# A reordered attention round with the next layer norm ahead, and expert merges placed inside the second output product

**Profile.** How to read it: one execution, slowest core, us unless ns; L and a number is a source line. 1 busy time by engine, 2 the same in 40 slices (tenths; PEclk the granted TensorE clock), 3 DMA queues, 4 the chain that set the end, 5 groups by cost and what they waited for, 6 DMA issues and landing times. The chain is left out here.

```text
span 1960.8 us, 29766 instructions
## 1 busy us (share of the span) xinstructions
PE 1767.4 (90%) x8898; PEld 916.3 (47%) x8898; DVE 1319.7 (67%) x3721; ACT 827.1 (42%) x2962; POOL 709.1 (36%) x903
## 2 busy tenths in 40 slices
PE   6889898989898989898989898989999877499997
PEld 3445555555555555555555545454545444133322
DVE  3657677777868687777777777777777655644443
ACT  1445454444545454545454545454545522122221
POOL 2444343343434334343433434343433320133332
PEclk9789999999999999999999999999999988699998
DMA  4000101010101010101010101010002243399983
GB/s 179 22 12 1 56 1 55 0 55 0 43 12 43 12 43 12 43 12 43 12 43 12 43 12 43 12 43 12 32 12 94 96 173 123 126 361 379 375 278 43
DMA packets 36515, 145.46 MB, mean 74 GB/s; under 512 B 3120, under 2 KB 3376, under 8 KB 32112
## 3 DMA queue, kind: packets, MB, share of 16 engines
q1 hardware_dynamic: 29296, 127.01, 16.8%
q0 software_dynamic: 7168, 17.83, 4.1%
HBM read 118.08 MB, written 26.76 MB: 74 GB/s over the span
## 5 line engine op out<-in xcount | busy, mean ns | idle before, releaser
L458 ACT ACTIVATE ex<-psum,low 128x128 f32<-128x128 f32 (+1 forms) x1024 | 416.6, 421 | 458.7 <-DVE low L663 458.7
L404 POOL TENSOR_SCALAR ex<-ex,rden 128x128 f32<-128x128 f32 (+1 forms) x512 | 404.9, 806 | 513.3 <-DVE cmul L672 513.3
L907 PE MATMUL psum<-wqkv_sb,xnT 128*128 128x512 f32 x768 | 355.8, 608 | 0.8 <-issue 0.8
L663 DVE TENSOR_REDUCE low<-psum 128x2 f32<-128x256 f32 (+1 forms) x512 | 259.6, 548 | 77.5 <-PE psum L937 77.5
L907 PE MATMUL psum<-wo_sb,oT 128*128 128x512 f32 x512 | 233.6, 611 | 33.8 <-ACT pexp L498 28.9
L907 PEld LDWEIGHTS psum<-wqkv_sb,xnT 128*128 128x128 f32 x768 | 140.6, 193 | 155.0 <-issue 155.0
L458 ACT ACTIVATION_READ_ACCUMULATOR ex<-psum,low 128x1 f32 x1024 | 211.2, 206 | 0.0
L681 DVE SCALAR_TENSOR_TENSOR diff<-ex,cmul 128x128 f32<-128x128 f32 (+1 forms) x512 | 189.4, 431 | 25.4 <-POOL ex L404 25.3
L383 POOL TENSOR_SCALAR ve<-mv 128x1 f32<-128x1 f32 x96 | 25.6, 267 | 441.3 <-DVE mv L628 441.3
L907 PEld LDWEIGHTS psum<-wo_sb,oT 128*128 128x128 f32 x512 | 97.8, 196 | 148.5 <-issue 142.7
L466 ACT COPY diffT<-psum 128x384 f32<-128x384 f32 x256 | 111.9, 500 | 127.0 <-PE psum L917 127.0
(11 more groups left out here) (169 smaller groups left out, 2529.7 us busy)
## 6 DMA issues: line engine op xcount, KB each, us to landing
w_slot<-wexp SPq DMA_DIRECT2D x32, 2304.0 KB, 11.4
table<-row SPq DMA_DIRECT2D x16, 576.0 KB, 2.8
xt<-x SPq DMA_DIRECT2D x16, 512.0 KB, 3.3
ct<-ctx SPq DMA_DIRECT2D x16, 512.0 KB, 3.2
x<-x SPq DMA_DIRECT2D x16, 512.0 KB, 3.2
out<-x SPq DMA_DIRECT2D x16, 512.0 KB, 2.7
wqkv_sb<-wqkv SPq DMA_DIRECT2D x3, 1024.0 KB, 8.8
wo_sb<-wo SPq DMA_DIRECT2D x1, 2048.0 KB, 15.0
```

Source lines behind the costliest of these rows:

```text
L404: ins = nc.gpsimd.tensor_scalar(ex[:, j % 2, 2 * h, s], ex[:, j % 2, 2 * h, s], rden[:, j % 2, k:k + 1], None, ALU.mult)
L458: ins = nc.scalar.activation(ex[:, j % 2, q, s], psum[:, q, s], ACT.Exp, bias=low[:, j % 2, k:k + 1], scale=-1.0, accum_out=den[:, j % 2, ...
L663: ins = vec.tensor_reduce(low[:, j % 2, at:at + 2], psum[:, 2 * h:2 * h + 2, t * P:P + 2 * t * P], AX.X, ALU.min)
L907: return nc.tensor.matmul(out_, lhsT, rhs, start=start, stop=stop)
```

**Starting point.**

| what | before |
|---|---|
| time, median of 3 (us) | 1957.85 (1955.16 to 1964.84) |
| time of the profiled execution (us) | 1962.56 |
| its span (us) | 1960.8 |
| TensorE busy | 1767.4 us, 90% |
| VectorE busy | 1319.7 us, 67% |
| ScalarE busy | 827.1 us, 42% |
| GpSimd busy | 709.1 us, 36% |
| mean granted TensorE clock | 0.966 |
| 700 to 800 us: TensorE, VectorE busy (us) | 94.26, 75.10 |
| 1700 to 1800 us: TensorE busy, DMA share | 90.17 us, 0.92 |
| 1800 to 1900 us: TensorE busy, DMA share | 91.72 us, 1.01 |

**Task.**

```python
x = x + attn(layernorm(x))                # q, k, v, RoPE, 16 heads of 2 x 32, 4 key heads
#   diff = softmax(q1 k1) - lam * softmax(q2 k2), causal; out = diff @ v
#   group norm of out over (tokens, head), times gn_w, plus gn_b; times 0.8; @ Wo
x = x + xattn(layernorm(x), ctx)          # features as tokens: 512 x 512 scores, softmax, times V
h = layernorm(x)
x = x + moe(h)
# moe: probs = softmax(h @ router_w.T); the top 8 of 64 experts; weights normed to 1;
#   each expert takes its first 64 tokens (the others are dropped):
#   y = (silu(xg @ w1.T) * (xg @ v1.T)) @ w2;  out[token] += y * weight
```

**Patch.** In the attention part the layer norm of a sequence (stage 1) moves from the first half of its round to the start of the second half of the round before, and the load of x one round ahead with it. The second normalisation of the row for the routing moves from the end of the round to the start of the next. The routing product goes ahead of the transposes of xn. In slots 7 to 9 TensorE's order of transposes, weighing and scores changes, and seven of eight `bn_aggr` are issued earlier. In the experts the odd pair of a quad is now merged from the lower half of the partitions into the upper one; both merges are issued inside the second output product of the next even pair, between its two matrix products, in place of one merge in each pair ahead of the transposes of the tokens. The diff is cut to its core.

```diff
-            if 1 in rd.stages and more:
-
-                sp.wait_ge(normed[0], TT * (r + 2))
-                alone(sp)
-                sp.dma_start(xt[:, :, :], rows_of(x, r + 2)).then_inc(x_in, 16)
             if 4 in rd.stages:
                 sp.wait_ge(row_in, r - 1)
                 alone(sp)
                 sp.dma_start(rows_of(table, r - 2), row[:, :, :]).then_inc(row_done, 16)
+            if 1 in rd.stages and more:
+
+                sp.wait_ge(normed[0], TT * (r + 3))
+                alone(sp)
+                sp.dma_start(xt[:, :, :], rows_of(x, r + 3)).then_inc(x_in, 16)
...
-                if s1:
+                if rd.key == -1:
                     root(0, r + 1, 0)
                     root(0, r + 1, 1)
                 if s2:
@@ -419,6 +423,10 @@
                 return
             if s3:
                 root(1, r - 1, 0)
+            if s1 and more:
+                root(0, r + 2, 0)
+                root(0, r + 2, 1)
+            if s3:
                 root(1, r - 1, 1)
             for s in range(2, UNITS):
...
@@ -538,11 +546,11 @@
                     halves(turns, "rT1", rT[:, 2:4, :])
                 if s3:
                     halves(sums, "vx0", vx[:, 0:2, :])
-                if s1:
-                    halves(turns, "xnT0", xnT[:, 0:2, :])
                 if s4:
                     route(0)
                     route(1)
+                if s1:
+                    halves(turns, "xnT0", xnT[:, 0:2, :])
                 unit(1)
...
@@ -561,11 +569,12 @@
             unit(6)
             if s1:
                 value(1)
+            if s3:
+                for q in range(2):
+                    halves(turns, f"pT{q}", prT[:, :, q * P:(q + 1) * P])
             if s2:
                 exponentials(UNITS - 1, 1)
             if s3:
-                for q in range(2):
-                    halves(turns, f"pT{q}", prT[:, :, q * P:(q + 1) * P])
                 halves(sums, "vx1", vx[:, 2:4, :])
             if s2:
                 turned(UNITS - 2)
...
                     emptied(dve, sums, f"h{t}")
-                    measure(1, TT + t, x1[:, t, :])
+                    measure(1, TT + t, x1[:, t, :], r - 1)
 
             last = s3 and not s1 and not s2
+
+            def normal_rows(b):
+
+                dve.wait_ge(x_in, b * 16 + 16)
+                for t in range(TT):
+                    measure(0, t, xt[:, t, :], b)
+                for t in range(TT):
+                    normalise(0, t, xt[:, t, :], xn[:, t, :], b)
 
             def first_half():
...
@@ -780,17 +799,17 @@
                 if s3:
                     ps, freed = filled(dve, sums, "gvar")
                     vec.tensor_scalar(gve[:, :], ps[:, 0:UNITS], EPS, None, ALU.add).then_inc(freed, 1)
+                if s4:
+                    if not isinstance(r, int) or r > 2:
+                        dve.wait_ge(row_done, (r - 2) * 16)
+                    for t in range(TT):
+                        normalise(1, TT + t, x1[:, t, :], row[:, t, 0:D], r - 2)
                 if s2:
                     lowest(1, 0)
-                if s1:
-                    dve.wait_ge(x_in, (r + 1) * 16 + 16)
-                    for t in range(TT):
-                        measure(0, t, xt[:, t, :])
+                if rd.key == -1:
+                    normal_rows(r + 1)
                 if s2:
                     reciprocals(0)
-                if s1:
-                    for t in range(TT):
-                        normalise(0, t, xt[:, t, :], xn[:, t, :])
                 if s3:
                     dve.wait_ge(groot, r)
                     after(3, vec.tensor_tensor(ga[:, :], grs[:, :], gnw[:, :], ALU.mult))
@@ -801,18 +820,18 @@
                     ins.then_inc(gdone, 1)
                 if s2:
                     lowest(1, 1)
-                if s1:
-                    halves(turns, "xnT1", xnT[:, 2:4, :])
                 if last:
                     residual(0)
                     residual(1)
                     for t in range(TT):
-                        normalise(1, t, x1[:, t, :], xn2[:, t, :])
+                        normalise(1, t, x1[:, t, :], xn2[:, t, :], r - 1)
                 if s4:
                     for t in range(TT):
                         ps, _ = filled(dve, sums, f"route{t}")
                         after(4, vec.tensor_reduce(rmx[:, t:t + 1], ps[:, 0:EXPERTS], AX.X, ALU.max))
                         vec.tensor_scalar(rnm[:, t:t + 1], rmx[:, t:t + 1], -1.0, None, ALU.mult).then_inc(rmax_in, 1)
+                if s1:
+                    halves(turns, "xnT1", xnT[:, 2:4, :])
                 if s2:
                     difference(0)
                     lowest(2, 0)
...
                     constants_later()
             if "b" not in part:
                 return
-            early, middle, late, end, rest_of = ([0], [1], [2, 3, 4, 5], [6], [7]) if last else ([0, 1, 2], [3], [4, 5], [6, 7], [])
+            early, fourth, middle, late, end, rest_of = (([0], [], [1], [2, 3, 4, 5], [6], [7]) if last else
+                                                         ([0, 1, 2], [3], [4], [5], [6, 7], []))
+            if s1 and more:
+                normal_rows(r + 2)
             if s3 and not last:
                 residual(1)
             unit(2)
             if s3 and not last:
                 for t in range(TT):
-                    normalise(1, t, x1[:, t, :], xn2[:, t, :])
+                    normalise(1, t, x1[:, t, :], xn2[:, t, :], r - 1)
             if s1:
                 rope(0)
...
@@ -867,6 +890,11 @@
             sort(*end)
             mixed(0)
             sort(*rest_of)
+            if s2:
+                emptied(dve, sums, f"pv{UNITS - 2}")
+                alone(dve)
+                for j in range(UNITS - 1):
+                    vec.bn_aggr(gmv[:, j, :], go6[:, j, :])
             if s1:
                 lowest(UNITS, 0)
             unit(9)
@@ -874,9 +902,7 @@
 
                 emptied(dve, sums, f"pv{UNITS - 1}")
                 alone(dve)
-                for j in range(UNITS):
-                    ins = vec.bn_aggr(gmv[:, j, :], go6[:, j, :])
-                ins.then_inc(gstat, 1)
+                vec.bn_aggr(gmv[:, UNITS - 1, :], go6[:, UNITS - 1, :]).then_inc(gstat, 1)
...
             mixed(1)
-            if s3:
-                if not rd.first(3):
-                    dve.wait_ge(row_done, (r - 1) * 16)
-                for t in range(TT):
-                    normalise(1, TT + t, x1[:, t, :], row[:, t, 0:D])
...
-            def unit(s):
-                if s2 and s < UNITS:
+            def visit(s):
+                if s2:
                     pe.wait_ge(head_done[0], r * UNITS + (s + 1))
                     scores([(s, 1), (s + 1, 0)] if s + 1 < UNITS else [(s, 1)])
-                if s2 and 2 <= s <= UNITS:
-                    weigh(s - 2)
+
+            def collect(j):
+                if s2:
+                    weigh(j)
...
@@ -1030,15 +1053,15 @@
             if s3:
                 context_v(0)
 
-            unit(1)
-            if s1:
-                pe.wait_ge(normed[0], (r + 2) * TT)
-                turn_chunks("xnT", xn)
+            visit(1)
             if s4:
                 emptied(pe, turns, "rT0")
                 emptied(pe, turns, "rT1")
                 for t in range(TT):
                     product(f"route{t}", [[(rT[:, c, t * P:(t + 1) * P], wr_sb[:, c, :]) for c in range(KC)]], EXPERTS)
+            if s1:
+                pe.wait_ge(normed[0], (r + 2) * TT)
+                turn_chunks("xnT", xn)
             if s3 and not last:
                 pe.wait_ge(gdone, r)
                 output(0)
...
@@ -1094,27 +1121,30 @@
                 context_scores(2)
                 context_scores(3)
 
-            unit(6)
+            visit(6)
+            collect(4)
             if s1:
                 qkv(1, 2)
             late(6)
 
-            unit(7)
+            visit(7)
             if s3:
                 turn_weights(0)
                 turn_weights(1)
+            collect(5)
+            if s3:
                 context_v(1)
             late(7)
             if s3:
                 turn_weights(2)
                 turn_weights(3)
+
+            collect(6)
             if s1:
 
                 pe.wait_ge(rope_sum, (r + 2) * (3 * TT))
                 turn("kT", [qk[:, t, (UNITS + g) * P:(UNITS + g + 1) * P] for g in range(2) for t in range(TT)])
                 turn_queries(0)
-
-            unit(8)
             if s3:
                 emptied(pe, turns, "pT2")
                 emptied(pe, turns, "pT3")
@@ -1123,14 +1153,13 @@
                 mixed(0)
             late(8)
             if s1:
-                turn_queries(1)
                 emptied(pe, turns, "kT")
                 emptied(pe, turns, "qT0")
                 if s2:
                     pe.wait_ge(head_done[0], r * UNITS + UNITS)
                 scores([(0, 0)])
-            if s2:
-                weigh(UNITS - 1)
+                turn_queries(1)
```

(74 more changed lines are left out.)

**After the run.** Run time went down by 3.8%.

The changed kernel takes 1884.05 us (median of 4 runs, 1872.91 to 1885.16) against 1956.51 us (median of 4 runs) of the kernel before on the same chip: a ratio of 0.9617 with a 95% interval of 0.9562 to 0.9672.

What follows compares the result with a forecast made beforehand. TensorE was taken to pace the attention loop, scatter-adds the experts until about 1868 us. Terms gave 3.3 us a round, 46 us over about 14 rounds, plus some 7 us in experts; forecast 1907 us, 1885 to 1940 in 8 of 10 cases.

Steps and rivals of the forecast that it cites:

- The wait for the exponential: Attention loop: earlier routing product and layer norm leaving VectorE's first half save 1.4 of TensorE's 2.2 us wait a round.
- VectorE being later behind the moved layer norm: Attention loop: a charge of 0.6 us a round because the moved layer norm makes VectorE later.
- The strongest way to the other side: Attention slots 2 to 6: moved layer norm delays attention differences, costing 1 us a round net, for 1972 us; slower 0.05.
- The wait for the variance: Attention loop: TensorE's 1.5 us a round wait for the group-norm variance read should go, with row normalisation behind it.
- The new order of slots 7 to 9 and the aggregations issued earlier: Attention loop: earlier aggregations save 0.7 us a round, the new slot order 0.3 us, half the context-weights wait.
- The statistics' wait: Attention loop: TensorE's 0.7 us a round wait for group-norm statistics, saved as seven of eight aggregations leave their chain.
- The experts: Expert part: free merges save 2.0 us a quad, cross product waits about 1 us; mainly last five quads gain, some 7 us.

**Why the prediction was right in direction and 23 us too high.**

The main cause: the layer norm of the next sequence, some 3.4 us on VectorE (720.50 to 722.36 and 722.73 to 724.25 us in the trace before, waits inside it included), stood ahead of the router's work in the first half of each round, and the changed kernel does it where VectorE used to stand idle. TensorE waited 2.2 us a round for the router's exponential, which waits for VectorE. Taken alone into the kernel before, this move ended that wait entirely and brought 1957.8 us to 1936.0 us; put back in the changed kernel, it cost 40.5 us (1924.6 us). All parts of the attention loop together made a round 5.40 us shorter, 98.92 to 93.52 us, and the 13 loop rounds 74.7 us.

This is VectorE in the first half of a round, before (start us, us, instructions, idle before), with the layer norm and, behind it, the maximum that the router's exponential waits for:

```profile
720.50 0.68 DVE L626 BATCH_NORM_STATS2 st<-xt 128x6 f32<-128x512 f32 x1
...
723.72 0.60 DVE L633 TENSOR_SCALAR xn<-xt,mv,rstd 128x512 f32<-128x512 f32 x1 [0.46 <-POOL rstd L385]
...
724.90 3.24 DVE L800 TENSOR_SCALAR oT<-oT,ga,gb 128x256 f32<-128x256 f32 x8
728.06 1.01 DVE L663 TENSOR_REDUCE low<-psum 128x2 f32<-128x256 f32 x2
728.99 0.68 DVE L637 COPY xnT<-psum 128x512 f32<-128x512 f32 x1
729.59 0.21 DVE L814 TENSOR_REDUCE rmx<-psum 128x1 f32<-128x64 f32 x1
...
745.23 0.69 DVE L710 TENSOR_TENSOR x<-x,psum 128x512 f32<-128x512 f32 x1 [5.73 <-PE psum L907]
```

And after, the same maximum and the new place of the layer norm:

```profile
784.29 3.29 DVE L819 TENSOR_SCALAR oT<-oT,ga,gb 128x256 f32<-128x256 f32 x8
787.50 1.01 DVE L674 TENSOR_REDUCE low<-psum 128x2 f32<-128x256 f32 x2
788.43 0.21 DVE L831 TENSOR_REDUCE rmx<-psum 128x1 f32<-128x64 f32 x1
...
799.14 0.69 DVE L635 BATCH_NORM_STATS2 st<-xt 128x6 f32<-128x512 f32 x1 [0.30 <-issue]
...
804.56 0.69 DVE L721 TENSOR_TENSOR x<-x,psum 128x512 f32<-128x512 f32 x1 [1.79 <-PE psum L928]
```

Before, VectorE is never idle for over 0.5 us between the layer norm and the maximum, and then stands for 5.73 us until the second output product is done. After, it scales oT 1.56 us ahead of the scores of slot 1 (784.29 against 785.85 us; before it was 0.77 us behind them), reaches the maximum while the routing product is still running, and of the 5.73 us idle 1.79 us are left, so even with the layer norm there it waits for TensorE and not the other way round. The Trainium skill, in Perfetto Trace Analysis under Optimization Strategy, says to find the gaps on the engine that matters, then what releases it, and then how to make that start sooner. The trace agrees: the maximum came sooner once the 3.4 us of work that stood ahead of it on its own engine had been moved.

Point by point:

- The wait for the exponential: the step that failed. The prediction gave one term, 1.4 of the 2.2 us a round, to two moves together: the layer norm leaving VectorE's first half, and the routing product going ahead of the transposes of xn, whose 1.09 us were to fill the wait. Only the filler had a row behind it; what VectorE's shorter queue is worth was not worked out, and the same move was charged 0.6 us in another place. The runs showed the reverse. With the routing product put back behind those transposes a round was only 0.33 us longer (1888.0 us); the layer norm alone took 2.11 us off a round. The term is 2.4 us, not 1.4, and nearly all of it comes from VectorE's queue. The new order by itself on the kernel before was not run; with the layer norm put back in the first half, TensorE waited 2.6 us a round in spite of the filler.
- VectorE being later behind the moved layer norm, 0.6 us a round taken off: did not happen. No wait for it is in the list of waits, since the layer norm went into idle time; the prediction has no row on where VectorE stood idle. The strongest way to the other side, that TensorE would wait for the attention differences in slots 2 to 6, rested on the same omission: in the steady rounds after, the only wait for a difference is of 0.2 us, in slot 7.
- The wait for the variance, 1.5 us, which moving the row normalisation behind the variance read was to end: right in mechanism, too small in size. With the row normalisation put back alone the kernel took 1907.1 us, 1.80 us a round more; the wait itself was 1.5 us, and the product that it cuts in two took 3.94 us instead of 3.68 us.
- The new order of slots 7 to 9 and the aggregations issued earlier, 1.0 us: with all of it undone a round was 1.20 us longer (1903.7 us), but the gain was not where it was sought. The statistics' wait, from which 0.7 us were counted, went only from 0.73 to 0.62 us. What went are the small waits for the context weights and half of those for the transposed differences (9 instead of 18 between 500 and 1400 us).
- The sum: the parts are 2.11 for the layer norm, 0.33 for the order, 1.80 and 1.20, together 5.44 us against 5.40 us measured in the whole. That takes the layer norm as it was measured alone on the kernel before, and the three others as undone in the changed one. Undone in the changed kernel the layer norm costs more, 3.58 us a round: the row normalisation now stands in the same half, and part of it is the slower clock (rounds at full clock were 2.81 us longer). The prediction's were 1.4, 1.5, 1.0 and -0.6, together 3.3 us; of the 2.1 us between, 1.6 are the first term and the charge of 0.6 us. That the parts add up so closely is partly luck, given the choice just named. Over the program the prediction's terms, 46 and 7 us, give 1905 us, and the forecast of 1907 us stands 2 us above them without a reason. A part of the surplus is not in any wait: TensorE's busy time fell 0.78 us a round with no work taken away, 0.26 us of it in the product named above.
- The clock, not among the prediction's terms: the kernel before had three stretches of 100 us at a mean granted clock of 0.98, some 4.5 us in all; the changed one had 1.00 through the loop.
- The experts, 7 us: too much. The prediction let both merges of a quad (2.0 us) run for nothing, charged the cross product about 1 us of waiting, and counted mainly the last five quads, behind the scatter-adds; these figures alone give 5 us. The trace shows 2.2 us, and with the old experts under the new attention part the kernel took 1885.9 us, 1.8 us more, which the runs cannot tell from nothing. Without this error in the other direction the forecast would have been further off.

Why so little in the experts, although the merges now run beside the second output product? They do, with starts 10 ns apart, in the timeline of TensorE after:

```profile
1668.77 0.64 PE L1472 MATMUL psum<-y,same 64*64 64x512 f32 x1
1668.78 0.64 PE L1463 MATMUL psum<-w_slot,gT 64*64 64x512 f32 x1
1668.79 0.64 PE L1472 MATMUL psum<-y,same 64*64 64x512 f32 x1
1668.79 0.64 PE L1463 MATMUL psum<-w_slot,gT 64*64 64x512 f32 x1
```

That agrees with the Trainium skill, TensorEngine Tiling (Array Packing), Key Properties: different tiles of the array can load weights and multiply in parallel. The Trainium skill, TensorEngine Tiling (Array Packing), PSUM Bottleneck, adds that tiling does not speed up the evacuation of PSUM; here the copy out of PSUM that each cross product waits for took 0.60 us before and 0.71 us after. Waits in the experts, TensorE's and ScalarE's, before (1720 to 1940 us):

```profile
PE psum L1436 <- ACT y L1258: 12.1, 5, 4.0
ACT y L1258 <- DMA out<-y,to_idx: 43.0, 7, 8.9
```

And after (1640 to 1870 us):

```profile
PE psum L1459 <- ACT gT L1283: 20.5, 7, 4.4
PE psum L1481 <- DVE y L1376: 15.9, 16, 1.0
ACT y L1290 <- DMA out<-y,to_idx: 67.4, 11, 10.4
```

The cross product waits about 1 us in each of the 16 quads, as forecast. The wait for the scatter-adds did not go away: ScalarE still stands until rows have been added, and TensorE now meets it at the copy of the gated values (20.5 us) instead of at the merge (12.1 us). The DMA share was 1.02 from 1724 to 1849 us before and 0.99 to 1.03 from 1657 to 1820 us after, and the long scatter-adds on the chain took 17.58 to 19.42 us before and 16.78 to 18.59 us after: in that stretch the work saved on TensorE turned into waits. A part was paid in the clock as well. The granted clock was 1.00 from 1724 to 1849 us before and 0.92 from 1657 to 1820 us after, and the output layer's first product behind a long scatter-add ran at 0.50 (1.2 GHz) in three of five places after, and in one of five before. The chain that ended last shows such a product at full and at half clock, before and after:

```profile
1806.48 1.01 PE psum L1427 x4
```

```profile
1710.34 1.98 PE psum L1459 x4
```

Where the scatter-adds no longer set the pace, the saving per quad is the one forecast: two successive cross products start 14.46 us apart before (1882.46 and 1896.92 us) and 13.44 us after (1820.24 and 1833.68 us). All this is read from the traces; no run took the DMA load away or held the clock, so how the missing microseconds divide between the two stays open.

**What to carry to other kernels.**

When an engine waits for a result, look in the releaser's own queue for what stands ahead of the releasing instruction and could be done in that engine's idle time. Here that was worth 2.11 us a round, and filler for the engine that waits 0.33 us, measured where the queue was already shorter. Before pricing a moved block as a cost, look for an idle stretch of its length at its new place; here 5.73 us of idle time took in the moved block of 3.4 us for nothing. And where two resources are full at once, as TensorE and the DMA engines in these experts, saving on one alone may only change the kind of wait: here it left waits of another kind, a lower clock and little of the time saved.

**What was not expected of the hardware.**

- A wait of a few microseconds can cost a second time through the granted clock. With the layer norm back in the first half TensorE waited 2.6 us a round; the clock was 0.98 in every other stretch of 100 us, and the output product behind the wait took 7.11 us in some rounds and 8.80 us in six others; in one of these the clock fell to 0.50 (1.2 GHz) from 1295 to 1297 us. With waits of 1.5 us and less (the changed kernel, and the layer norm ahead alone) it stayed at 1.00, the full 2.4 GHz, from 200 to 1400 us. The kernel before, with 2.2 us, had 0.98 up to 500 us and 1.00 after, so the length of the wait does not settle it alone.
- Moving aggregations ahead hardly shortened the statistics' wait: they were moved in front of another link of its chain. VectorE's timeline before and after:

```profile
708.30 1.02 DVE L663 TENSOR_REDUCE low<-psum 128x2 f32<-128x256 f32 x2 [0.90 <-PE psum L937]
...
710.09 0.64 DVE L878 BATCH_NORM_AGGREGATE gmv<-go 128x2 f32<-128x6 f32 x8
```

```profile
771.85 0.58 DVE L897 BATCH_NORM_AGGREGATE gmv<-go 128x2 f32<-128x6 f32 x7
772.34 0.99 DVE L674 TENSOR_REDUCE low<-psum 128x2 f32<-128x256 f32 x2
773.24 0.42 DVE L700 BATCH_NORM_STATS2 go<-psum 128x6 f32<-128x256 f32 x1
...
774.09 0.18 DVE L905 BATCH_NORM_AGGREGATE gmv<-go 128x2 f32<-128x6 f32 x1
```

Before, VectorE waited 0.90 us for the scores ahead of that chain; after, it comes to them late, straight from the seven aggregations of 0.58 us. Measured from the start of those scores on TensorE (707.31 and 770.37 us), the last aggregation, 0.46 us shorter, starts 0.94 us later than before and so ends 0.48 us later. The unrolled round 1, which has no sorting, shows no such wait after the change.
